# A state-space scan with C read from PSUM, its products shared by two engines, and its states summed by transposes

**Trace summary.** One profiled execution on the slowest core, in us unless ns is written; L12 is line 12 of the kernel. 1 busy time (PEld: TensorE's weight loads), 2 busy tenths in 40 slices (PEclk: granted clock), 3 DMA queues, 4 the chain that ended last, 5 costly groups with the idle time before them and its releaser, 6 DMA issues.

```text
span 1381.1 us, 18552 instructions
## 1 busy us (share of the span) xinstructions
PE 1116.1 (81%) x4156; PEld 745.3 (54%) x4156; DVE 868.8 (63%) x745; ACT 520.5 (38%) x697; POOL 606.3 (44%) x424
## 2 busy tenths in 40 slices
PE   4657667677668756763499999999999999999994
PEld 2223222223223322323478888888888888888883
DVE  3799999999999999993732434343253434324321
ACT  3754456555654565222221323232231323213210
POOL 0398498668976798630201222222122222223211
PEclk8688888899778888895599999999999999999998
DMA  5333342336234524334521424242142433414210
GB/s 158 139 122 121 124 137 91 123 121 230 72 110 139 197 91 148 113 104 166 193 107 46 167 101 167 106 164 98 38 160 99 143 124 104 166 48 167 92 40 30
DMA packets 68892, 168.01 MB, mean 122 GB/s; under 512 B 9039, under 2 KB 11599, under 8 KB 68865
## 3 DMA queue, kind: packets, MB, share of 16 engines
q1 hardware_dynamic: 59824, 139.41, 29.4%
q0 software_dynamic: 9040, 28.32, 6.3%
HBM read 343.60 MB, written 18.35 MB: 262 GB/s over the span
## 4 chain that ended last, share of the span: by engine, by line
PE 49%; DVE 2%; DMA 1%; issue 0%; POOL 0%; ACT 0%; POOLq 0%; DVEq 0%
PE hp L1433 10%; PE hp L1432 10%; PE hp L1434 10%; PE yp L1432 5%; PE yp L1434 5%; PE yp L1433 5%; PE tp L1473 2%; PE xp L1426 1%; PE hp L1417 1%; PE yp L1481 0%; DMA work<-xln_dram,index 0%; DMA work<-out_dram,acc_index 0%; DMA out_dram<-work,out_index 0%; DVE R L1299 0%; POOL index L1045 0%
## 5 line engine op out<-in xcount | busy, mean ns | idle before, releaser
L293 POOL TENSOR_TENSOR ring<-du,bc 128x1024 f32<-128x1024 f32 x128 | 361.6, 2848 | 149.2 <-DMA bc<-bcs 80.9
L681 PE MATMUL yacc<-ring,ident 128*128 128x512 f32 x512 | 292.8, 711 | 139.0 <-DVE ring L544 138.2
L532 DVE TENSOR_TENSOR_SCAN ring<-dA,ring 128x1024 f32<-128x1024 f32 x128 | 290.9, 2275 | 6.8 <-ACT dA L356 3.5
L681 PEld LDWEIGHTS yacc<-ring,ident 128*128 128x128 f32 x512 | 106.4, 224 | 308.4 <-DVE ring L544 209.1
L356 ACT ACTIVATE dA<-delta,Acol 128x511 f32<-128x511 f32 (+1 forms) x256 | 165.7, 681 | 223.5 <-DVE ring L532 223.3
L1432 PE MATMUL hp<-w_hi,xT_hi 128*128 128x512 f32 x592 | 237.5, 401 | 0.9 <-DVE xT_lo L1329 0.9
L1433 PE MATMUL hp<-w_lo,xT_hi 128*128 128x512 f32 x592 | 236.6, 400 | 0.0
L1434 PE MATMUL hp<-w_hi,xT_lo 128*128 128x512 f32 x592 | 232.9, 393 | 0.0
L544 DVE TENSOR_TENSOR ring<-ring,bc 128x1024 f32<-128x1024 f32 x128 | 217.9, 1707 | 0.0
L1350 DVE TENSOR_TENSOR work<-hp,work 128x512 f32<-128x512 f32 x74 | 51.0, 690 | 232.3 <-PE hp L1434 194.4
L1069 POOL COPY out_index<-out_tab 128x1 uint32 x37 | 6.7, 181 | 356.4 <-DVE work L1336 356.4
(11 more groups left out here) (177 smaller groups left out, 1186.5 us busy)
## 6 DMA issues: line engine op xcount, KB each, us to landing
stage<-in_L_ffn_w_kernel_dram SPq DMA_DIRECT2D x160, 1024.0 KB
stage<-in_L_ffn_wo_kernel_dram SPq DMA_DIRECT2D x78, 1024.0 KB
bc<-bcs SPq DMA_DIRECT2D x128, 512.0 KB, 4.5
xall<-in_x_dram SPq DMA_DIRECT2D x1, 4096.0 KB, 15.1
xln_dram<-xlnb SPq DMA_DIRECT2D x4, 1024.0 KB, 7.8
out_dram<-xall SPq DMA_DIRECT2D x4, 1024.0 KB, 9.4
ctx_rows<-in_ctx_dram SPq DMA_DIRECT2D x4, 512.0 KB, 4.9
work<-xln_dram,index POOLq DMA_INDIRECT x39, 3.8
```

The lines of the kernel that those rows point to most:

```text
L293: g_.tensor_tensor(ring[:, n % RING, :].rearrange("p (e l) -> p e l", e=2), cols(du, b, h * 2 * L, 2 * L).rearrange("p (e l) -> p e l", e= ...
L532: v_.tensor_tensor_scan(ring[:, n % RING, :], dA[n % 2][:, :, :].rearrange("p e l -> p (e l)"), ring[:, n % RING, :], 0.0, ALU.mult, ALU.a ...
L681: last = t_.matmul(yacc[:, e, :], ident[:, :], ring[:, n % RING, e * L:(e + 1) * L], start=False, stop=(n == UPH - 1))
```

**Old kernel.**

| what | value |
|---|---|
| three timed executions, median | 1383.33 us (1378.83 to 1387.89) |
| profiled execution, span | 1381.1 us |
| state-space part, VectorE full | from about 70 us to about 627 us |
| VectorE busy, 200 to 350 us / 350 to 500 us | 148.18 / 148.54 of 150 us |
| GpSimd busy, the same stretches | 116.78 / 116.91 us |
| ScalarE busy, the same stretches | 84.62 / 80.84 us |
| TensorE busy, the same stretches | 101.19 / 109.95 us, granted clock 0.87 / 0.83 |
| one 128x128 transpose of the gated y on TensorE (L731), median | 273 ns |
| GpSimd's wait for B and C from DRAM ahead of L293 | 80.9 us in all |
| TensorE busy, 700 to 1381 us (experts) | 662.48 us |

**Reference program.**

```python
u = silu(conv(x) + conv_b)
x_dbl = einsum('ke,bel->bkl', x_proj_w, u)          # dt_lo, B, C
delta = softplus(dt_proj_w @ dt_lo + dt_proj_b)
def step(state, xs):
    dA = exp(d_t[..., None] * A)
    state = state * dA + (d_t * u_t)[..., None] * B_t[:, None, :]
    y_t = einsum('ben,bn->be', state, C_t)
y = (y + D * u) * silu(z)                            # z = layernorm(x)
x = x + swapaxes(y, 1, 2)
x = x + moe(layernorm(x))                            # top 2 of 8 experts, not touched
```

**Patch.**

- C for VectorE is no longer loaded by DMA. TensorE spreads row n of C over all partitions in one PSUM bank (`Cb`), and VectorE's product reads it there.
- Of the 16 states of each half, five (2, 5, 8, 11, 14) have their product with C made by GpSimd, from C broadcast by DMA. GpSimd makes the product with B four units ahead (`LEAD`).
- The dA pairs become three single banks (`SB`); a unit's scan is issued as two scans of 512 steps, with no zero column.
- TensorE sums the states by accumulating transposes, two units behind (`LAG`), so that y stands transposed in PSUM (`yT`); silu(z) is transposed once per sequence (`zsT`). The transposes of y fall away. GpSimd instead of VectorE adds the gated y to x.
- The loop over the middle sequences is written out, and the places of the slipped-in work are set anew.

```diff
+SB = 3
+LEAD = 4
+LAG = 2
+POOL_C = (2, 5, 8, 11, 14)
...
-        bc = sb("bc", [P, 4, 2, 2, L])
+        bB = sb("bB", [P, 4, 2, L])
+        bC = sb("bC", [P, 4, L])
-        dA = [ctx.enter_context(nc.psum_tensor(f"dA{i}", [P, 2, L], fp32)) for i in range(2)]
-        yacc = ctx.enter_context(nc.psum_tensor("yacc", [P, 2, L], fp32))
+        dA = [ctx.enter_context(nc.psum_tensor(f"dA{i}", [P, L], fp32)) for i in range(SB)]
+        Cb = ctx.enter_context(nc.psum_tensor("Cb", [P, L], fp32))
+        yT = ctx.enter_context(nc.psum_tensor("yT", [P, LB, 2 * P], fp32))
...
+            def times_c(q):                              # GpSimd
+                j = NTH_POOL[q]
+                pool.wait_ge(scan_done, 2 * q + 2)
+                pool.wait_ge(C_in[j % 4], 16 * (j // 4 + 1))
+                C = bC[:, j % 4:j % 4 + 1, :].to_broadcast([P, 2, L])
+                states = ring[:, q % RING, :].rearrange("p (e l) -> p e l", e=2)
+                g_.tensor_tensor(states, states, C, ALU.mult).then_inc(hc_pool, 1)
+            def add_y(b, h):                             # GpSimd
+                pool.wait_ge(y_gated, 2 * b + h + 1)
+                xs = xall[:, b * LB:(b + 1) * LB, h * 2 * P:(h + 1) * 2 * P]
+                g_.tensor_tensor(xs, g[:, :, :], xs, ALU.add).then_inc(x_added, 1)
...
+            for q in range(LEAD):
+                times_b(q)
+            for b in range(NB):
+                for s in range(LEAD, UPB + LEAD):
+                    q = b * UPB + s
+                    if q < NU:
+                        times_b(q)
+                    if q - LEAD in NTH_POOL:
+                        times_c(q - LEAD)
...
+            def exp_dA(q):                               # ScalarE
+                for e in range(2):
+                    r, eb = 2 * q + e, 2 * h + e
+                    if r >= SB:
+                        act.wait_ge(scan_done, r - SB + 1)
+                    a_.activation(dA[r % SB][:, :], db(b, eb * L, L), ACT.Exp, scale=Acol[:, eb, n:n + 1]).then_inc(exp_done, 1)
...
+            def scan(q):                                 # VectorE
+                dve.wait_ge(dbu_done, q + 1)
+                for e in range(2):
+                    r = 2 * q + e
+                    dve.wait_ge(exp_done, r + 1)
+                    o = ring[:, q % RING, e * L:(e + 1) * L]
+                    v_.tensor_tensor_scan(o, dA[r % SB][:, :], o, 0.0, ALU.mult, ALU.add).then_inc(scan_done, 1)
+            def times_c(q):                              # VectorE
+                dve.wait_ge(scan_done, 2 * q + 2)
+                dve.wait_ge(C_full, NTH_DVE[q] + 1)
+                states = ring[:, q % RING, :].rearrange("p (e l) -> p e l", e=2)
+                v_.tensor_tensor(states, Cb[:, :].unsqueeze(1).to_broadcast([P, 2, L]), states, ALU.mult).then_inc(hc_dve, 1)
...
+            def fill_c(q):                               # TensorE
+                if NTH_DVE[q] > 0:
+                    pe.wait_ge(hc_dve, NTH_DVE[q])
+                at, rows = DR + DS + n, DR + 2 * DS
+                t_.matmul(Cb[:, :], ident[0:rows, at:at + 1].to_broadcast([rows, P]), xdbl[:, b % 2, :], start=True, stop=True).then_inc(C_full, 1)
+            def acc(q):                                  # TensorE
...
+                if q in NTH_POOL:
+                    pe.wait_ge(hc_pool, NTH_POOL[q] + 1)
+                else:
+                    pe.wait_ge(hc_dve, NTH_DVE[q] + 1)
+                for t in range(LB):
                     for e in range(2):
-                        last = t_.matmul(yacc[:, e, :], ident[:, :], ring[:, n % RING, e * L:(e + 1) * L], start=False, stop=(n == UPH - 1))
+                        last = t_.matmul(yT[:, t, e * P:(e + 1) * P], ring[:, q % RING, e * L + t * P:e * L + (t + 1) * P], ident[:, :],
+                                         start=False, stop=(n == UPH - 1), is_transpose=True, skip_group_check=True)
                 last.then_inc(acc_done, 1)
...
+            for b in range(NB):
+                for s in range(UPB):
+                    q = b * UPB + s
+                    if q in NTH_DVE:
+                        fill_c(q)
+                    if q >= LAG:
+                        acc(q - LAG)
+                    if s == 0 and nxt:
+                        ctx_T(b + 1)
...
```

More of the change, by code:

```diff
@@ L106, in mamba_block @@
[L106 to L109, removed]
+        abs_done, relu_done, soft_y, soft_w, soft_ln, soft_loss, soft_sub, delta_ready, du_ready, zs_ready = (
+            sem(n) for n in ("abs_done", "relu_done", "soft_y", "soft_w", "soft_ln", "soft_loss", "soft_sub",
+                             "delta_ready", "du_ready", "zs_ready"))
+        y_gated = sem("y_gated")
+        x_added, stats2, guess2, rstd2_ok, xln_done, xln_out = (sem(n) for n in
+            ("x_added", "stats2", "guess2", "rstd2_ok", "xln_done", "xln_out"))
@@ new lines, in mamba_block @@
+        pool_step, dve_step, act_step = sem("pool_step"), sem("dve_step"), sem("act_step")
+        USES = ["W0", "W1", "XPT", "DTT"]
+        USES += [f"{n}.0" for n in ("T0", "T1", "X0", "X1", "X2", "X3", "XP", "DT0", "DT1", "DT2", "DT3")]
+        for b in range(NB):
+            nxt, rest = b + 1 < NB, b > 0
+            USES += [f"{n}.{b + 1}" for n in ("T0", "T1") if nxt]
+            USES += [f"{n}.{b}" for n in ("Z0", "Z1", "Z2", "Z3") if rest]
+            USES += [f"{n}.{b + 1}" for n in ("X0", "X1") if nxt]
+            USES += [f"{n}.{b}" for n in ("Z0", "Z1", "Z2", "Z3") if not rest]
+            USES += [f"{n}.{b + 1}" for n in ("X2", "X3") if nxt]
+            USES += [f"{n}.{b - 1}" for n in ("G0", "G1") if rest]
+            USES += [f"{n}.{b + 1}" for n in ("XP", "DT0", "DT1", "DT2", "DT3") if nxt]
+            USES += [f"{n}.{b - 1}" for n in ("G2", "G3", "LG") if rest]
@@ L111, in bank @@
+        USES += [f"{n}.{NB - 1}" for n in ("G0", "G1", "G2", "G3", "LG")]
+        USE = {n: i for i, n in enumerate(USES)}
         def bank(k):
             return pp[k % 2]
-        def before(k, turns=0):
-            return k // 2 + (PER_TURN // 2) * turns
-        block = ctx.enter_context(nc.Block())
[L120 to L124, removed]
@@ L148, in fresh, with nth @@
[L148 to L177, removed]
+        def nth(k):
+            return k // 2 + 1
@@ new lines, in q0, with ub, db, dub @@
+        def q0(b, h):
+            return b * UPB + h * UPH
+        def ub(b, lo, n):
+            return u[:, b % 2, lo:lo + n]
+        def db(b, lo, n):
+            return delta[:, b % 2, lo:lo + n]
+        def dub(b, lo, n):
+            return du[:, b % 2, lo:lo + n]
+        def row(t, b, i):
+            return t[:, b * LB + i, :]
+        def units():
+            for b in range(NB):
+                for h in range(2):
+                    for n in range(UPH):
+                        yield q0(b, h) + n, b, h, n
@@ L185, in _ @@
+        UNIT = {q: (b, h, n) for q, b, h, n in units()}
+        NU = len(UNIT)
+        ON_POOL = [q for q in UNIT if UNIT[q][2] in POOL_C]
+        ON_DVE = [q for q in UNIT if UNIT[q][2] not in POOL_C]
+        NTH_POOL = {q: j for j, q in enumerate(ON_POOL)}
+        NTH_DVE = {q: j for j, q in enumerate(ON_DVE)}
+        block = ctx.enter_context(nc.Block())
         @block.sync
@@ L209, in load_bc @@
[L209 to L223, removed]
+                if b > 0:
+                    sp.wait_ge(freed[USE[f"T1.{b - 1}"] % 2], nth(USE[f"T1.{b - 1}"]))
@@ L248, in _ @@
-            load_bc(NB - 1, 0)
-            load_bc(NB - 1, 1)
-            store_xln(NB - 2)
+            store_bc(0)
+            for b in range(NB):
+                sp.wait_ge(bcs_out, 16 * (b + 1))
+                for s in range(UPB):
+                    q = b * UPB + s
+                    if s % 2 == 0:
+                        load_B(q)
+                    if q in NTH_POOL:
+                        load_C(q)
+                    if s == 12 and b + 2 < NB:
+                        load_ctx(b + 2)
+                    if s == 24 and b > 0:
+                        store_xln(b - 1)
+                if b + 1 < NB:
+                    store_bc(b + 1)
@@ L278, in rstd, with rstd_1, rstd_2 @@
                 g_.tensor_tensor(nm[:, :], mv[:, :, 0], rs[:, 3, :], ALU.mult).then_inc(pool_step, 1)
-                hold(pool, pool_step, steps + 5)
+                pool.wait_ge(pool_step, steps + 5)
                 g_.tensor_scalar(nm[:, :], nm[:, :], -1.0, None, ALU.mult).then_inc(done, 1)
-            def unit(b, h, n):
-                c = n // 2
+            def rstd_1():
+                pool.wait_ge(rstd1_guess, 1)
+                rstd(rs1, mv1, nm1, 1, rstd1_ok)
+            def rstd_2(b):
+                pool.wait_ge(guess2, b + 1)
+                rstd(rs2, mv2, nm2, 6 + 5 * b, rstd2_ok)
@@ L327, in _ @@
-            turn(0, rest=False)
-            with pool.Fori(1, NB - 1) as b:
-                turn(b)
-            turn(NB - 1, nxt=False)
-            rstd2(NB - 1)
```

(305 more changed lines are left out.)

502 lines of the change are left out of this document (167 added, 335 removed).

**Forecast.** VectorE was taken to bound the kernel up to about 627 us; afterwards GpSimd's 475 us plus 35 us of stalls give 510 us against 557 us, 47 us less: 1336 us, between 1308 and 1366 us.

**Outcome.** Run time went down by 4.2%.

| | before | after |
|---|---|---|
| median of three timed executions | 1383.33 us | 1322.82 us (1321.90 to 1325.02) |
| ratio after to before, 95% interval | | 0.9576 (0.9535 to 0.9617) |
| span of the profiled execution | 1381.1 us | 1322.3 us |
| first matmul of the experts starts at | 649.39 us | 590.74 us |
| VectorE busy, 200 to 350 us | 148.18 us | 130.82 us |

The change made the kernel 60.5 us faster (the difference of the medians). The two profiled spans are 58.8 us apart, and the experts start 58.65 us earlier: all of it was won in the state-space part.

The account below looks back on a forecast made before the run.

Parts of the forecast that it names:

- The product reading PSUM ends the mutual stretching: With C in PSUM, VectorE and GpSimd stop slowing each other: 1.21 us per VectorE product, 2.35 us per GpSimd product.
- The engines' work: In the stretch up to about 627 us, VectorE works some 437 us against 549 us before, GpSimd 475 us.
- GpSimd, as the longest engine, sets the pace, and 35 us of stalls come on top: GpSimd, 475 us, becomes longest by a little; 35 us of stalls make 510 us where the stretch took 557 us.
- The strongest other side: TensorE becomes the link, 1395 us: Everybody waits for TensorE's eight transposes and fill, 4.4 us a unit; kernel 1395 us; any slower outcome had 0.05.

**Why the prediction was right, and where a step of it was off.**

The main cause of the measured outcome is that two parts of the change, C read from PSUM and the split (GpSimd making 40 of the 128 products with C), each a loss without the other, pay for each other. VectorE's busy time fell from 548 us (from 70 to 627 us) to 430 us (from 70 to 580 us), and about half of these 118 us came through as time; the rest went into VectorE's new waits, above all for TensorE. The frame is everything of the change but these two: halved scans, single dA banks, the sum by transposes, residual adds on GpSimd, the loop written out and the new places of the slipped-in work. Measured in it, with the ratio to the kernel before, timed beside each:

| | VectorE makes all products with C | GpSimd makes 40 of 128 |
|---|---|---|
| C in SBUF by DMA, no fills by TensorE | 1362.10 us, 0.9876 | 1386.21 us, 1.0049 |
| C in PSUM, filled by TensorE | 1414.84 us, 1.0260 | 1322.82 us, 0.9576 |

The frame alone brings 16 us. The split alone then loses 24 us: GpSimd is busy 149.45 of 150 us, with products that take 2824 and 2904 ns. C in PSUM alone loses 53 us: where the granted clock is 0.50, TensorE's fill (the matmul that spreads C over the bank) and eight transposes take 3.90 us a unit, against about 3.5 us of VectorE's, and the fill waits for the last product while the next product waits for the fill. VectorE waited 68.4 us for C. Together they gain 39 us over the frame. With C in PSUM, GpSimd's products take 2357 ns (B) and 2379 ns (C) and can all be carried; with 40 products on GpSimd there are 40 fills fewer, and VectorE waited only 25.0 us for C. The wait is measured. That it shrinks because VectorE scans two units in a row while TensorE catches up is argued from the order of the work, and no run changed the number of fills alone.

**The product reading PSUM ends the mutual stretching.** Right. Forecast were 1.21 us for VectorE's product and 2.35 us for GpSimd's; measured, 1207 and 2357 ns, and the longest of VectorE's was 1225 ns. (The 2.35 us was read from a subtraction of the same shape in the softplus, not from a product with B; the size held.) With the split kept and C put back in SBUF, fills and all, VectorE's product took 2075 ns and the kernel 1397.12 us, 74 us more; without the fills, which nobody read then, it still took 1386.21 us. The Trainium skill, "SBUF — State Buffer", section "Who interferes with whom", says that a VectorE instruction with two SBUF inputs contends with a GpSimd instruction that reads SBUF, for a shared port pair that is an exclusive lock, and that a VectorE instruction with at most one SBUF input, outside the modes that use two ports, does not. The traces agree: in the kernel before, a product with two SBUF inputs took between 1191 and 3399 ns, the longest being as long as one of 1.19 us and most of a 2.35 us product of GpSimd, while the scans, which read one operand from PSUM, never passed 1226 ns for a half in any run, beside the same GpSimd work.

**The engines' work.** Right in size. Forecast, for the state-space part, were 437 us for VectorE and 475 us for GpSimd; from 70 to 580 us VectorE was busy 429.6 us (113.98 + 130.82 + 128.94 + 55.84), and GpSimd from the start to 580 us 465.0 us.

**GpSimd, as the longest engine, sets the pace, and 35 us of stalls come on top.** This is the step that was off. The state-space part from 70 us to the experts' preparation took 498.4 us (557 less 58.65) where 510 us was forecast, 475 of GpSimd's work and 35 of stalls; 451.2 us of GpSimd's work lay in it, so the time beside it was 47 us and the work in it smaller, as 13.8 us of it came before 70 us. The work was put 24 us too high and the stalls 12 us too low, so that half of the first error was taken back by luck. And the pace is not GpSimd's by what was measured: VectorE waited for it 4.1 us ahead of its scans, for TensorE 45.8 us (25.0 for C, 20.8 for the logits). With four states of 16 on GpSimd instead of five its work shrank, and the kernel took 1360.94 us, 38 us more, with 55.7 us of waiting for C. GpSimd was not far off all the same, busy 139.97 of 150 us; six states of 16 were not tried.

**The strongest other side: TensorE becomes the link, 1395 us.** It did not happen in the changed kernel, but the mechanism is real, and one part of the change away. With C in PSUM and all products on VectorE, stretches of the kernel run at TensorE's rhythm, and it takes 1414.84 us. A fill and eight transposes were put at about 3.2 us a unit (1 us, and eight times 273 ns); that adds up transposes that overlap, and hides the clock. In one trace, with C in SBUF, no split and the unread fills kept, they took 1.12 and 1.09 us in one unit and 2.04 and 1.97 us in another 8.5 us earlier:

```profile
384.60 2.04 PE L664 MATMUL Cb<-xdbl,ident 48*128 48x512 f32 x2 [3.73 <-DVE ring L546]
...
386.57 1.97 PE L683 MATMUL yT<-ident,ring 128*128 128x128 f32 x8
...
391.66 1.09 PE L683 MATMUL yT<-ident,ring 128*128 128x128 f32 x8
...
393.11 1.12 PE L664 MATMUL Cb<-xdbl,ident 48*128 48x512 f32 x2 [0.35 <-DVE ring L546]
```

The same trace has the granted clock of the two stretches (the third number from the end of a line; before it busy us and instructions of TensorE, its weight loads, VectorE, ScalarE and GpSimd):

```profile
384.60:388.60 4.00, 4.00 (x12) 2.50 (x13) 3.97 (x4) 2.95 (x4) 0.00 (x0) 0.50 0.51 192
391.60:394.30 2.70, 2.29 (x12) 1.20 (x11) 2.48 (x3) 0.00 (x0) 1.63 (x2) 1.00 0.04 15
```

The long durations stand at 0.50 and the short ones at 1.00, the clock's two levels, 1.2 and 2.4 GHz. The changed kernel has both too: eight transposes took 1.97 us at 303.08 us, where the granted clock was 0.50, and 1.09 us at 321.46 us, where it was 1.00. From 200 to 350 us it was 0.87 before, 0.77 after and 0.70 with C in PSUM but no split. So a fill and eight transposes take about 2.2 us at the upper level and 3.9 us at the lower: beside VectorE's 3.5 us a unit they hide at the one and not at the other.

**What to carry to other kernels.**

When GpSimd and VectorE both read pairs of SBUF operands, put one operand of VectorE's in PSUM before moving work to GpSimd: here, in the new frame, the move alone cost 24 us and both together gained 39. Count what fills that PSUM operand: a single bank makes a round in which producer and consumer wait for each other, and its length is to be taken at the lower of TensorE's clock levels as well (3.9 us here, not 2.2). A second bank for C was not tried. And an engine busy 93% of a stretch need not set its pace; look at who waits for whom, and which wait ends last.

**What the runs showed of the hardware.**

- Where transposes took the place of the 128x512 matmuls and no fills ran, TensorE was busy 95.02 of 150 us at a granted clock of 0.65; before, with the matmuls, 101.19 us at 0.87. Other parts differ too, so the cause was not isolated.
- Accumulating eight 128x128 fp32 transposes in PSUM took 1.97 us at a granted clock of 0.50 and 1.09 us at 1.00 (the changed kernel at 303 and 321 us).
- Spreading a 512-step row over 128 partitions with a matmul (48 rows in, fp32) took 2.04 us at a granted clock of 0.50 and 1.12 us at 1.00 (the changed kernel at 315 and 320 us).
- Halving a scan of 1024 steps costs little: 2.33 us for two halves against 2.275 us for one.
